# Expert half groups in two column halves, the last feed-forward step in two halves, the last kept rows as one batch

**Profiler page.** One profiled execution on the slowest core, in us unless ns is written; L12 is line 12 of the kernel. 1 busy time (PEld: TensorE's weight loads), 2 busy tenths in 40 slices (PEclk: granted clock), 3 DMA queues, 4 the chain that ended last, 5 costly groups with the idle time before them and its releaser, 6 DMA issues.

```text
span 686.5 us, 21118 instructions
## 1 busy us (share of the span) xinstructions
PE 606.8 (88%) x6874; PEld 397.4 (58%) x6874; DVE 478.7 (70%) x1326; ACT 409.1 (60%) x856; POOL 380.4 (55%) x709
## 2 busy tenths in 40 slices
PE   1368999999999999999999999997999999999930
PEld 0124566566666666666666666654566766776630
DVE  4356888888788888888888888764699985331460
ACT  3105767777676777777777777767555553633640
POOL 4004566666665666676676666657211227777454
PEclk9969999999999999999999999999999999999975
DMA  3443433343333333333433333300231213552420
GB/s 89 108 116 96 108 99 104 86 103 93 82 94 100 89 87 100 95 85 96 102 83 92 99 92 86 84 23 26 79 99 49 76 51 99 160 148 77 144 66 33
DMA packets 104342, 61.71 MB, mean 90 GB/s; under 512 B 20950, under 2 KB 95015, under 8 KB 104272
## 3 DMA queue, kind: packets, MB, share of 16 engines
q1 hardware_dynamic: 99616, 54.30, 29.9%
q0 software_dynamic: 1920, 3.79, 1.9%
q10 hardware_dynamic: 2760, 3.03, 1.5%
HBM read 32.04 MB, written 29.26 MB: 89 GB/s over the span
## 4 chain that ended last, share of the span: by engine, by line
PE 77%; DVE 4%; ACT 4%; DMA 4%; issue 4%; SPq 2%; POOL 2%; ACTq 1%; DVEq 0%; POOLq 0%
PE bank L747 14%; PE bank L711 10%; PE bank L762 9%; PE bank L885 8%; PE bank L816 8%; PE bank L766 4%; PE bank L952 3%; PE bank L792 3%; PE bank L807 2%; PE bank L724 2%; PE bank L937 2%; PE bank L779 2%; PE bank L693 2%; DMA q_ring<-shift_out 2%; PE bank L683 2%
## 5 line engine op out<-in xcount | busy, mean ns | idle before, releaser
L1877 POOL TENSOR_SCALAR_AFFINE_SELECT probs<-probs 128x256 f32<-128x256 f32 (+1 forms) x384 | 189.4, 499 | 161.8 <-ACT probs L1091 155.2
L1091 ACT ACTIVATE probs<-bank 128x512 f32<-128x512 f32 x384 | 215.1, 596 | 51.1 <-PE bank L747 50.8
L1374 DVE TENSOR_REDUCE row_max<-bank 128x2 f32<-128x512 f32 (+8 forms) x384 | 192.7, 550 | 33.2 <-PE bank L724 31.0
L747 PE MATMUL bank<-q_ring,KM 128*128 128x256 bf16 (+1 forms) x1024 | 142.8, 248 | 7.5 <-ACT probs L1091 4.7
L747 PEld LDWEIGHTS bank<-q_ring,KM 128*128 128x128 bf16 x1024 | 69.5, 98 | 69.2 <-issue 32.4
L711 PE MATMUL bank<-KM,q_ring 128*32 128x512 bf16 (+6 forms) x1536 | 96.4, 339 | 10.4 <-DMA KM<-stacked_parts 5.5
L762 PE MATMUL bank<-probs,V 128*32 128x256 f32 x1024 | 80.8, 388 | 2.1 <-POOL probs L1877 2.1
L1104 ACT ACTIVATE KM<-bank,fb 128x512 f32<-128x512 f32 x64 | 43.6, 686 | 56.3 <-PE bank L816 55.1
L816 PE MATMUL bank<-x1T_all,fw 128*128 128x512 f32 x128 | 64.3, 621 | 1.3 <-ACT KM L1104 1.2
L885 PEld LDWEIGHTS bank<-fw,KM 128*128 128x128 f32 x512 | 60.0, 192 | 5.4 <-issue 5.3
L885 PE MATMUL bank<-fw,KM 128*128 128x128 f32 x512 | 61.5, 277 | 0.0
(11 more groups left out here) (190 smaller groups left out, 999.4 us busy)
## 6 DMA issues: line engine op xcount, KB each, us to landing
stacked_parts<-parts SPq DMA_DIRECT2D x128, 64.0 KB, 2.1
KM<-stacked_parts SPq DMA_DIRECT2D x126, 48.0 KB
q_ring<-stacked_parts SPq DMA_DIRECT2D x94, 48.0 KB
x_in<-in_L_attn_x SPq DMA_DIRECT2D x32, 128.0 KB, 2.3
stacked_parts<-parts SPq DMA_DIRECT2D x32, 128.0 KB, 2.0
x_rows<-x SPq DMA_DIRECT2D x32, 128.0 KB, 1.8
x_biased_rows<-x_biased SPq DMA_DIRECT2D x32, 128.0 KB, 2.1
x_in<-x_biased_rows SPq DMA_DIRECT2D x16, 256.0 KB, 2.8
```

Of the source, the lines that this page charges most:

```text
L747: mm = pe.matmul(score_ps[i % 2][:, h * width:(h + 1) * width], KM[b.mod][:, first + h, j, kb * P:(kb + 1) * P], QS[b.mod][:, j, kb * P:T] ...
L1091: act.activation(probs[:, i, :], score_ps[i % 2][:, :], ACT.Exp, scale=SCALE).then_inc(p_sb, 1)
L1374: reduced = dve.tensor_reduce(row_max[:, s, g0:g0 + count], max_ring[u % 2][:, at:at + count * keys].rearrange("p (g k) -> p g k", k=keys) ...
L1877: pool.affine_select(out=diag, in_=diag, pattern=[[0, heads], [1, P]], compare_op=ALU.is_ge, fill=0.0, base=0, channel_multiplier=-1).then ...
```

**Starting point.**

| what | before |
|---|---|
| time, median of 3 runs | 691.11 us (689.44 to 693.34) |
| the profiled execution's own time | 688.28 us |
| its span | 686.5 us |
| granted TensorE clock, mean | 0.97 |
| TensorE busy | 606.8 us (88%) |
| VectorE busy | 478.7 us (70%) |
| ScalarE busy | 409.1 us (60%) |
| GpSimd busy | 380.4 us (55%) |

**Task.**

```python
x = _layernorm(x + attention(x))
logits = xf @ Wr                                     # xf: 8192 tokens of 128
scores, experts = top_k(softmax(logits), 2)          # scores normalised to sum 1
y_fb = gelu(xf @ fw1 + fb1) @ fw2 + fb2              # for tokens that overflow
for e in range(8):                                   # CAP = 320 tokens each
    eligible = assign.any(-1) & ~fb_mask
    keep = eligible & (rank < CAP)
    overflow = eligible & ~keep
    y = where(overflow, y_fb, y)
    h = gelu(xf[idx] @ W1[e] + b1[e])
    y_e = h @ W2[e] + b2[e]
    y = y.at[idx].add(y_e * (w_e[idx] * valid))
x = _layernorm(x + y)
```

**Patch.** An expert's second matmul is laid out anew. Full groups come first for both experts of a pair. The half group of the even expert and that of the odd one are both computed behind the odd expert's full groups, their matmuls taken in turn, into the lower and upper 64 rows of one block; so the hidden values have three buffers and not two, and the next pair's first W2 load waits for one expert more. In the last feed-forward step the output goes in halves into two banks; the statistics, the 1/sqrt and the stores go in halves too, and VectorE normalises them with one operation that subtracts the mean and multiplies. The last two batches of kept rows (three and two groups) become one of five, VectorE normalises them, and GpSimd computes their 1/sqrt between the second and the third scatter into the output.

```diff
-COMBINED = ((0, 2), (2, 5), (5, 8), (8, 10))
+COMBINED = ((0, 2), (2, 5), (5, 10))
...
         heT = [KM[2 + i][:, :, :, :].rearrange("p g j t -> p (g j t)").bitcast(F32)[:, 0:FC * CAP]
-               .rearrange("p (c t) -> p c t", c=FC) for i in range(2)]
+               .rearrange("p (c t) -> p c t", c=FC) for i in range(2)] + [
+                   q_floats[:, 0:FC * CAP].rearrange("p (c t) -> p c t", c=FC)]
...
+        last_out_banks = [ff_out_bank[(STEPS - 1) % 2], expert_hidden_bank[0]]
...
+        def biased(e):
+
+            return e // 2 * 4 + (4 if e % 2 else 1)
...
                 if e >= 2:
-                    sp.wait_ge(ey_ps, e - 1)
+                    sp.wait_ge(ey_ps, e if e % 2 == 0 else e - 1)
...
-            store_out(15)
+            for half in range(2):
+                sp.wait_ge(out_sb, (STEPS - 1) * 4 + 2 * half + 2)
+                sp.dma_start(out_wide[STEPS - 1][:, 2 * half:2 * half + 2, :],
+                             y_out[(STEPS - 1) % 2][:, 2 * half:2 * half + 2, :]).then_inc(out_dma[(STEPS - 1) % 2], 16)

             for i in range(2):
-                sp.wait_ge(out_dma[i], 16 * (STEPS // 2))
+                sp.wait_ge(out_dma[i], 16 * (STEPS // 2 + i))
...
+            def last_out(half):
+
+                if half == 0:
+                    pe.wait_ge(sum2, STEPS - 2)
+                    pe.wait_ge(gelu_sb, STEPS * FC)
+                for s in (2 * half, 2 * half + 1):
+                    for c in range(FC):
+                        mm = pe.matmul(last_out_banks[half][:, s * D:(s + 1) * D], hT[(STEPS - 1) % 2][:, c, s * P:(s + 1) * P],
+                                       fw2[:, c, :], start=(c == 0), stop=(c == FC - 1))
+                mm.then_inc(ff_ps, 1)
...
-                    pe.wait_ge(ye_sb, e * 2)
-                pieces = ((0, P, 0), (P, P, 0), (2 * P, HALF_ROW, 0)) if e % 2 == 0 else \
-                    ((0, HALF_ROW, HALF_ROW), (HALF_ROW, P, 0), (HALF_ROW + P, P, 0))
-                for n, (at, rows, to) in enumerate(pieces):
+                    pe.wait_ge(ye_sb, biased(e - 1))
+                for n in range(2):
+                    at = (e % 2) * HALF_ROW + n * P
                     for c in range(FC):
-                        mm = pe.matmul(expert_out_bank[to:to + rows, n * D:(n + 1) * D], heT[e % 2][:, c, at:at + rows],
+                        mm = pe.matmul(expert_out_bank[:, n * D:(n + 1) * D], heT[e % 3][:, c, at:at + P],
                                        w2[e % 2][:, c, :], start=(c == 0), stop=(c == FC - 1))
+                if e % 2 == 1:
+                    for c in range(FC):
+                        for half, at in ((0, 2 * P), (1, 0)):
+                            mm = pe.matmul(expert_out_bank[half * HALF_ROW:(half + 1) * HALF_ROW, 2 * D:3 * D],
+                                           heT[(e - 1 + half) % 3][:, c, at:at + HALF_ROW], w2[half][:, c, :],
+                                           start=(c == 0), stop=(c == FC - 1))
...
-            ff_out(15, 0, 1, 2, 3)
+            last_out(0)
+            last_out(1)
...
-                if e >= 2:
-                    act.wait_ge(ey_ps, e - 1)
+                if e >= 3:
+                    act.wait_ge(ey_ps, e - 1 if e % 2 else e - 2)
                 for c in range(FC):
                     act.wait_ge(eh_ps, e * FC + (c + 1))
-                    act.activation(heT[e % 2][:, c, :], expert_hidden_bank[c % 2][:, 0:CAP], ACT.Gelu,
+                    act.activation(heT[e % 3][:, c, :], expert_hidden_bank[c % 2][:, 0:CAP], ACT.Gelu,
...
-            normalise(15)
-            normalise_kept(2)
-            normalise_kept(3)
...
-                if odd:
-                    halves = (((slice(HALF_ROW, P), slice(2, 3)), (slice(HALF_ROW, P), slice(0, 1))),
-                              ((slice(0, P), slice(3, 5)), (slice(0, P), slice(1, 3))))
-                else:
-                    halves = (((slice(0, P), slice(0, 2)), (slice(0, P), slice(0, 2))),
-                              ((slice(0, HALF_ROW), slice(2, 3)), (slice(0, HALF_ROW), slice(2, 3))))
+                whole = slice(3, 5) if odd else slice(0, 2)
                 dve.wait_ge(ey_ps, e + 1)
                 if pair >= 2:
                     dve.wait_ge(ye_dma[pair % 2], pair // 2 * 16 * PAIR_GROUPS)
-                for (rows, groups_), (_, from_) in halves:
-                    count = groups_.stop - groups_.start
-                    dve.tensor_tensor(to[rows, groups_, :], ps[rows, from_, :],
-                                      b2[rows, e:e + 1, :].to_broadcast([rows.stop - rows.start, count, D]),
-                                      ALU.add).then_inc(ye_sb, 1)
+                dve.tensor_tensor(to[:, whole, :], ps[:, 0:2, :], b2[:, e:e + 1, :].to_broadcast([P, 2, D]),
+                                  ALU.add).then_inc(ye_sb, 1)
+                if odd:
+                    for half in range(2):
+                        rows = slice(half * HALF_ROW, (half + 1) * HALF_ROW)
+                        dve.tensor_tensor(to[rows, 2:3, :], ps[rows, 2:3, :], b2[rows, e - 1 + half:e + half, :],
+                                          ALU.add).then_inc(ye_sb, 1)
...
+            last = STEPS - 1
+            last_resid, last_out_tile = resid2[last % 4], y_out[last % 2]
+
+            def last_statistics(half):
+                of = slice(2 * half, 2 * half + 2)
+                dve.wait_ge(ff_ps, last + half + 1)
+                if half == 0:
+                    dve.wait_ge(x1_in_dma[last % 2], 16 * (last // 2 + 1))
+                    dve.wait_ge(out_sb, last * 4 - 12)
+                dve.tensor_tensor(last_resid[:, of, :], last_out_banks[half][:, 2 * half * D:(2 * half + 2) * D],
+                                  x1_in[last % 2][:, of, :], ALU.add).then_inc(sum2, 1)
+                dve.wait_ge(sum2, last + half + 1)
+                for s in (2 * half, 2 * half + 1):
+                    dve.bn_stats(stats2[:, s, :], last_resid[:, s, :]).then_inc(ln2, 1)
+                if half == 0:
+                    dve.wait_ge(rstd2_sb, last * 3)
+                dve.wait_ge(ln2, last * 9 + 5 * half + 2)
+                for s in (2 * half, 2 * half + 1):
+                    dve.bn_aggr(mean_var2[:, s, :], stats2[:, s, :]).then_inc(ln2, 1)
+                dve.wait_ge(ln2, last * 9 + 5 * half + 4)
+                dve.tensor_scalar(var_eps2[:, of], mean_var2[:, of, 1], EPS, None, ALU.add).then_inc(ln2, 1)
+
+            def last_normalise(half):
+                if half == 0:
+                    dve.wait_ge(out_sb, last * 4)
+                    dve.wait_ge(out_dma[last % 2], last // 2 * 16)
+                dve.wait_ge(rstd2_sb, last * 3 + half + 1)
+                for s in (2 * half, 2 * half + 1):
+                    dve.tensor_scalar(last_out_tile[:, s, :], last_resid[:, s, :], mean_var2[:, s, 0:1],
+                                      rstd2[last % 2][:, s:s + 1], ALU.subtract, ALU.mult).then_inc(out_sb, 1)
+
+            def normalise_last_kept():
+                first, end = COMBINED[2]
+                dve.wait_ge(rstd3_sb, 7)
+                dve.wait_ge(kept_out, first)
+                for g in range(first, end):
+                    dve.tensor_scalar(y_kept[0][:, g, :], y_kept[0][:, g, :], mean_var3[:, g, 0:1], rstd3[:, g:g + 1],
+                                      ALU.subtract, ALU.mult).then_inc(kept_out, 1)
+
             ff_residual(12)
             combine_rows(0)
             combine_rows(1)
             ff_residual(13)
             ff_residual(14)
-            ff_residual(15)
+            last_statistics(0)
+            last_statistics(1)
+            last_normalise(0)
+            last_normalise(1)
             combine_rows(2)
-            combine_rows(3)
+            normalise_last_kept()
...
-                pool.wait_ge(ye_sb, 2 * e + 2)
+                pool.wait_ge(ye_sb, biased(e))
...
-            deviations(15)
-            kept_deviations(2)
-            kept_deviations(3)
+            pool.wait_ge(out_sb, (STEPS - 1) * 4 - 4)
+            for half in range(2):
+                of = slice(2 * half, 2 * half + 2)
+                pool.wait_ge(ln2, (STEPS - 1) * 9 + 5 * half + 5)
+                pool.tensor_tensor(rstd2[(STEPS - 1) % 2][:, of], var_eps2[:, of], minus_half[:, of],
+                                   ALU.pow).then_inc(rstd2_sb, 1)
             for i in range(2):
-                pool.wait_ge(out_dma[i], 16 * (STEPS // 2))
+                pool.wait_ge(out_dma[i], 16 * (STEPS // 2 + i))
             for g in range(KEPT_GROUPS):
+                if g == 2:
+                    first, end = COMBINED[2]
+                    pool.wait_ge(kept_var, 3)
+                    pool.tensor_tensor(rstd3[:, first:end], var_eps3[:, first:end], minus_half3[:, first:end],
+                                       ALU.pow).then_inc(rstd3_sb, 1)
                 pool.wait_ge(kept_out, g + 1)
```

**Forecast.** GpSimd's back-to-back scatters were taken to fix the kept rows, then VectorE to limit the last steps. Output scatters 1.7 to 2.5 us earlier, against 1.2 us for the power, net about 1.0 us: 690.1 us, range 687.4 to 692.0.

**Outcome.** About level: a run takes 0.41% less time than it did.

| what | before | after |
|---|---|---|
| time, median of 15 runs each, same chip | 690.61 us (689.44 to 693.34) | 688.13 us (685.57 to 690.42) |
| span of the profiled execution | 686.5 us | 686.2 us |
| TensorE busy | 606.8 us | 602.8 us |

The ratio of after to before is 0.9959, with a 95% interval of 0.9946 to 0.9971: the kernel became 2.5 us faster by the medians, 0.41% by the ratio.

A forecast was written before the change was run, and what follows sets the result against it.

The forecast's parts named there:

- faster expert outputs are worth next to nothing: Expert stage: faster outputs don't move the last buffer scatter; the last step gets only 0.25 us earlier.
- GpSimd issues the scatters of expert outputs back to back: Expert stage: GpSimd's 6.0 us idle is all issue, none on data, so it fixes when the kept rows load.
- At most 4.4 us leaves TensorE: Experts' half groups: 64 half-width instructions costing 8.7 us could cost half when run side by side in two column halves.
- VectorE becomes the limit: Steps 13 and 14: VectorE takes some 2.4 us each, until about 656.6, only 0.25 us earlier than before.
- The predicted end of the halves' statistics: Last feed-forward step: both halves' statistics end near 660.5, estimated from the row durations.
- The output scatters start 1.7 to 2.5 us earlier: Kernel's end: last store issued at about 662.0 instead of 663.7, so the ten output scatters start that much earlier.
- The power inside the scatters costs 1.2 us: Between second and third output scatter: power for the last five kept rows, estimated 1.2 us; 0.88 us for three.
- The second weights, loaded later, may stall the experts: Rival, expert stage: the stall reaches GpSimd; with the power also waiting, about 692.5 us; no chance of its own given.
- the power may wait for the five combined rows: Same rival, output scatters: the power waits for its input; with the weights' stall, about 692.5 us.

**Why the kernel became faster, and what the prediction missed.**

The main cause is the expert part. Its half groups, computed side by side, take 1.1 us of TensorE for a pair, 4.4 us instead of 8.7 us in all, and TensorE bound the last feed-forward steps. With the expert part alone the kernel takes 0.37% less (0.20 to 0.53), and with the whole change 0.41% less (0.29 to 0.54). By the traces, counted from the first gather of expert inputs to the end of the last scatter into the output, the expert part alone brings 2.73 us: the kept rows are combined 1.15 us earlier, and the last step's residual sum follows them 1.58 us sooner, since VectorE no longer waits 1.21 us for TensorE.

The changed end alone (last step in halves, last kept rows as one batch) brings 1.75 us by its trace and 0.31% by the clock (0.17 to 0.46), and both parts together 3.10 us. The gains overlap, because the halves take away most of the same wait: with them the last step's sum began 1.07 us sooner behind the kept rows even with the slower TensorE. What the end adds to the expert part is 0.37 us by the traces; the timed runs don't tell that from zero, nor do they tell the two parts alone from each other.

The prediction was 690.1 us, a fall of 0.5 to 1.3 us; measured were 688.13 us, a fall of 2.5 us by the medians. Direction and range held, the size was too small by more than half. The range of 4.6 us held by its width, for a main step of the sum was wrong. The step that failed is that faster expert outputs are worth next to nothing, 0 us for the last scatter into the buffer and 0.25 us for the last step, where that part alone brought 2.73 us. In the terms of the predicted sum, the traces have the kept rows combined 1.02 us earlier (predicted: nothing), the output scatters then started 3.33 us earlier (1.7 to 2.5), and the scatters taking 1.25 us longer (1.2). Point by point:

- *GpSimd issues the scatters of expert outputs back to back, so faster expert outputs don't move the last one.* This held for the issue: it ended 68.79 us behind the first gather before, 68.87 after. It missed the landing. The load of step 14's input, 256 KB, was issued beside that scatter (0.08 us behind its start) before the change. With TensorE faster, step 12's residual sum frees the load's buffer sooner, the load is issued 3.4 us ahead of the scatter instead, and the first combination of the kept rows then comes 3.99 us behind the scatter's issue, and not 5.09. With that load held back in the changed kernel it was 5.23 us again, and the end 1.20 us later by the trace. The Trainium skill says in "DMA: Bandwidth & Descriptors", section "Issuing engines are not separate DMA queues", that transfers started by different engines run on the same DMA engines and interleave. The traces agree: the kept rows' loads were issued 1.32 to 1.33 us behind the scatter in the whole change and in the four other kernels whose load was out of the way or moved (the expert part alone, the whole change with four batches again, the whole change with the last step whole again, the kernel before with the load moved back), and 2.0 to 2.5 us in the three where it met the scatter.
- *At most 4.4 us leaves TensorE.* It was 4.3 (8.7 less 4.4). The Trainium skill's "TensorEngine Tiling (Array Packing)", section "Key Properties", says that different tiles of the array can load weights and multiply in parallel. The trace agrees: 16 half-width instructions in turn on the two column halves took 1.09 us, about what 8 in a row on one half had taken before.
- *VectorE becomes the limit and ends step 14 only 0.25 us earlier than before, at 656.6.* The limit and the time held: that is 9.89 us behind the first combination, and with the change it was 9.83. But it isn't what the last step gains. Before the change VectorE then stood idle for TensorE 1.21 us, and the last step's sum came 11.37 us behind the first combination. With the expert part alone it came at 9.79 us, without a wait. So 1.6 us were there to be had, and they needed no change to the end. The predicted end of the halves' statistics, near 660.5 or 13.79 us behind the first combination, was too late as well; it was 13.18. The counter-test: with step 14's load moved out of the scatter's way in the kernel before, the kept rows came 1.07 us earlier and the kernel took 0.9993 of its time (0.9973 to 1.0012), since VectorE still waited 1.35 and 1.20 us for TensorE. The loads of the kept rows became worth something only once TensorE was faster.
- *The output scatters start 1.7 to 2.5 us earlier because the last store is issued earlier.* They started 3.33 us earlier, counted from the first combination. The end of the last store's issue came 2.30 us earlier, and before the change the store was not the gate: the scatters waited for GpSimd's own queue, which finished the last kept rows' 1/sqrt and products at 666.79 and issued the first scatter at 667.43. With the last step whole but that work put between the scatters, they started 2.78 us behind the end of the store's issue; by that distance, as an estimate, the store alone would have let them start at 666.87 before the change, 0.56 us sooner. With the halves kept but GpSimd's operations put back ahead of the scatters, the last store's data had moved by 662.50, the scatters started at 667.62, and the kernel took as long as before the change (1.0001, 0.9984 to 1.0018). Putting the 1/sqrt behind the first two scatters takes that gate away; then the store is the gate, and only then do the halves pay: the scatters started 2.31 us behind the issue of the last half store.
- *The power inside the scatters costs 1.2 us.* It took 1.22 us, and the ten scatters span 13.78 us instead of 12.53. This cost takes back most of what the end adds to the expert part: the scatters start 1.62 us earlier than with the expert part alone and end 0.37 us earlier.
- *The second weights, loaded later, may stall the experts, and the power may wait for the five combined rows.* TensorE waited 0.56 us for the weights once, and GpSimd's last scatter into the buffer was issued as before (68.87 us against 68.79). The power began at 668.23, right behind the second output scatter, and VectorE had its input ready at 667.72.

The halves have a price as well: VectorE waited 0.68 us for GpSimd's work on step 14 within the first of them, and a half costs more than half of a step (0.42 us for a sum of 256 columns, 0.69 us for one of 512).

**What to carry to other kernels.**

Compare waits, not ends: an engine that becomes the limit gives back the time for which it had waited for the former one, here 1.21 us in one row of the timeline that a comparison of ends doesn't show. Two changes that take away the same wait don't add: 2.73 and 1.75 us alone were 3.10 us together. An order of operations in one engine's queue can be a gate that no transfer shows; ask of every wait what the waiting engine was itself doing just before. And ask what a faster engine will request earlier: here a load moved out of the way of the scatter that mattered.

**What the runs showed of the hardware.**

A 256 KB load that another queue issued within half a microsecond of the start of an indirect scatter of 128 rows lengthened the time from the end of that scatter's issue to the release of what waited for it from 1.32 us to 2.0 to 2.5 us. GpSimd's power on 128 partitions took 0.72 us for two columns (mean of 32 in the kernel before), 0.85 to 0.88 for three, 1.03 for four (mean of 16) and 1.22 for five, so on such small tiles each further column cost about 0.15 to 0.2 us.
